# Mask turns moved between TensorE and the DMA, later row work, and a last block in two halves, in a two-layer graph attention kernel

**Profile.** The page is one execution under the profiler, slowest core; times in us unless marked ns, Lnnn a source line. Parts: engine busy times, 40 slices in busy tenths (PEclk is TensorE's granted clock), DMA queues, the critical chain, the costliest instruction groups (busy, mean ns, idle before and its releaser), DMA issues.

```text
span 502.0 us, 4770 instructions
## 1 busy us (share of the span) xinstructions
PE 486.2 (97%) x1335; PEld 231.4 (46%) x1335; DVE 429.8 (86%) x870; ACT 229.6 (46%) x404; POOL 136.2 (27%) x107
## 2 busy tenths in 40 slices
PE   8899999999999999999999999999999999999991
PEld 6545544444444444443444444444444444444440
DVE  5779899899968998699988998899979999799434
ACT  3777686668776786765652221113102300113132
POOL 1189995115101330013203460022101220031111
PEclk9999999999999999999999999999999999999996
DMA  8999999999999999999630000101110001001100
GB/s 301 385 356 390 349 293 359 376 330 342 330 339 378 348 349 259 355 376 351 198 117 1 21 22 0 43 1 42 42 42 1 29 14 42 1 1 42 42 22 22
DMA packets 73129, 91.72 MB, mean 183 GB/s; under 512 B 32585, under 2 KB 33166, under 8 KB 73102
## 3 DMA queue, kind: packets, MB, share of 16 engines
q1 hardware_dynamic: 69232, 84.10, 52.0%
q10 hardware_dynamic: 3870, 7.31, 4.1%
HBM read 79.83 MB, written 4.23 MB: 167 GB/s over the span
## 4 chain that ended last, share of the span: by engine, by line
PE 91%; DVE 6%; issue 1%; POOL 1%; ACT 0%; POOLq 0%; DVEq 0%; ACTq 0%
PE acc L1310 81%; PE turned L1227 3%; DVE weights L964 2%; DVE weights L960 2%; PE misc L1341 1%; PE acc L1292 1%; PE turned L1233 1%; PE misc L1329 1%; DVE agg L1061 0%; DVE rows L1006 0%; DVE rows L998 0%; PE acc L1250 0%; PE acc L1210 0%; DVE stats L1032 0%; PE acc L1216 0%
## 5 line engine op out<-in xcount | busy, mean ns | idle before, releaser
L1310 PE MATMUL acc<-weights,values 128*128 128x512 f32 x736 | 327.1, 593 | 1.5 <-DVE weights L964 0.9
L1310 PEld LDWEIGHTS acc<-weights,values 128*128 128x128 f32 x736 | 135.3, 190 | 156.5 <-issue 144.8
L964 DVE SCALAR_TENSOR_TENSOR weights<-r_rows,factor_t,mask_t 128x1024 f32<-128x1024 f32 x108 | 146.0, 1382 | 19.8 <-PE acc L1310 16.3
L1310 PE MATMUL acc<-mask_t,values 128*128 128x512 f32 x272 | 119.0, 592 | 0.0
L960 DVE SCALAR_TENSOR_TENSOR weights<-r_rows,factor_t,mask_t 128x1024 f32<-128x1024 f32 x76 | 94.2, 1278 | 8.2 <-PE acc L1310 7.0
L1310 PEld LDWEIGHTS acc<-mask_t,values 128*128 128x128 f32 x272 | 51.4, 190 | 63.1 <-issue 59.5
L597 ACT ACTIVATE mask<-adj_in 128x1024 fp8e4<-128x1024 int32 x72 | 72.1, 1049 | 7.9 <-PE acc L1310 7.1
L503 POOL TENSOR_TENSOR rstd<-variance,half_neg 128x4 f32<-128x4 f32 x16 | 28.8, 1801 | 165.0 <-DVE variance L1048 131.4
L591 ACT ACTIVATE mask_t<-adj_in 128x1024 fp8e4<-128x1024 int32 x48 | 52.4, 1138 | 13.1 <-PE acc L1310 11.1
L960 DVE SCALAR_TENSOR_TENSOR mask_t<-r_rows,factor_t,mask_t 128x1024 f32<-128x1024 f32 x36 | 46.4, 1330 | 1.7 <-PE acc L1310 1.7
L683 ACT ACTIVATE adj_in<-adj_in,shift_n,rstd 128x128 f32<-128x128 f32 x28 | 11.5, 482 | 74.0 <-DVE shift_n L1052 74.0
(11 more groups left out here) (166 smaller groups left out, 263.3 us busy)
## 6 DMA issues: line engine op xcount, KB each, us to landing
adj_in<-in_adj_dram SPq DMA_DIRECT2D x128, 512.0 KB, 6.3
mask_t<-in_L_gnn_inlayer_dram SPq DMA_DIRECT2D x8, 256.0 KB, 4.5
r_rows<-r_dram ACTq DMA_DIRECT2D x4, 512.0 KB, 6.4
x_dram<-rows ACTq DMA_DIRECT2D x8, 256.0 KB, 4.7
adj_in<-x_dram SPq DMA_DIRECT2D x8, 256.0 KB, 2.6
out_dram<-adj_in ACTq DMA_DIRECT2D x7, 256.0 KB, 2.0
mask_t<-in_x_dram SPq DMA_DIRECT2D x3, 512.0 KB, 6.5
values<-x_dram SPq DMA_DIRECT2D x6, 256.0 KB, 4.2
```

Of the source, the lines that this page charges most:

```text
L964: V.scalar_tensor_tensor(place_of(n), r_rows[:, seg % 2, :], factor_t[layer][:, jt:jt + 1], mask_bytes(g, q, k, 0, GROUP), ALU.max, ALU.mu ...
L1310: ins = mm(acc[seg % 2][b][:, :], values[:, jt, :], place_of(n)[:, b * BLOCK:(b + 1) * BLOCK], start=jt == 0, stop=jt == TILES - 1)
```

**Old kernel.**

| what | value |
|---|---|
| time, median of 3 | 502.04 us (501.24 to 503.87) |
| profiled execution | 503.79 us, span 502.0 us |
| TensorE busy | 486.2 us (97%) |
| VectorE busy | 429.8 us (86%) |
| ScalarE busy | 229.6 us (46%) |
| GpSimd busy | 136.2 us (27%) |
| chain that ended last | PE 91%, DVE 6% |

**Task.**

```python
# layer 0
h = inlayer2 @ W.T + b
logits = (h @ w1 + b1)[:, None] + (h @ w2 + b2)[None, :]
coefs = softmax(leaky_relu(logits, 0.01) - 1e9 * (adj <= 0), axis=-1)
x = layernorm(x + coefs @ x)
# layer 1
h = x @ W
e = leaky_relu((h @ a1)[:, None] + (h @ a2)[None, :], 0.2)
att = softmax(where(adj > 0, e, -1e12), axis=1)
x = layernorm(x + elu(att @ h))
```

**Patch.** The list of steps turned by DMA becomes 10, 11, 13, 14, ... 25, 26 and 28 to 31: 16 steps in place of 14. In layer 0 the second block of each group is added, shifted and scored at tiles 18, 21 and 28 of the next segment in place of 13, 16 and 23, its factors follow in a later turn of ScalarE's loop, and the first block is scored at tile 15 in place of 17. In the last segment `LAG` is 20, and the second block's products are cut into two halves of 256 columns with accumulators of their own; for the last 16 tiles all products of the first half come before those of the second. Each half is then kept, projected, divided and normalised by itself.

```diff
-    LAG = 16
-    BY_DMA = (8, 10, 12, 14, 16, 18, 20, 22, 24, 26, 28, 29, 30, 31)
+    LAG = 20
+    HALF_LAG = 16
+    BY_DMA = (10, 11, 13, 14, 16, 17, 19, 20, 22, 23, 25, 26, 28, 29, 30, 31)
...
             while len([1 for _, b in LAST_ORDER if b == 1]) < (i + 1) * (TILES - LAG) // TILES:
-                LAST_ORDER.append((len([1 for _, b in LAST_ORDER if b == 1]), 1))
-        LAST_ORDER += [(i, 1) for i in range(TILES - LAG, TILES)]
+                jt = len([1 for _, b in LAST_ORDER if b == 1])
+                LAST_ORDER += [(jt, 1), (jt, 2)]
+        for i in range(TILES - LAG, TILES - HALF_LAG):
+            LAST_ORDER += [(i, 1), (i, 2)]
+        LAST_ORDER += [(i, h) for h in (1, 2) for i in range(TILES - HALF_LAG, TILES)]
...
# ScalarE, the loop over chunks (n = 16 g + at)
-                if g >= 2 and at == 2:
+                if g >= 2 and at == 4:
                     store_r1(g - 2)
...
                     if at == 12:
-                        normalise(2 * g - 1)
-                    if at == 13:
                         make_factors(2 * g - 2)
                         if 2 * g >= X_BLOCKS:
                             load_resid(2 * g)
                     if at == 15:
-                        make_factors(2 * g - 1)
-                        if 2 * g >= X_BLOCKS:
-                            load_resid(2 * g + 1)
+                        normalise(2 * g - 1)
+                if (g >= 2 and at == 2) or n == CHUNKS - 1:
+                    done = g - 1 if n < CHUNKS - 1 else g
+                    make_factors(2 * done - 1)
+                    if 2 * done >= X_BLOCKS:
+                        load_resid(2 * done + 1)
...
# ScalarE, the end
+            keep_half(0)
+            act.wait_ge(y_made, BLOCKS - 2)
+            elu_half(0)
+            keep_half(1)
             act.wait_ge(shift_n_made, ALL)
-            A.activation(rows1[1][:, 0, :], rows1[1][:, 0, :], ACT.Identity, bias=shift_n[:, 0:1],
-                         scale=rstd[:, 0:1]).then_inc(normed_made, 1)
+            for s in range(2):
+                ins = A.activation(rows1[1][:, s, :], rows1[1][:, s, :], ACT.Identity, bias=shift_n[:, s:s + 1],
+                                   scale=rstd[:, s:s + 1])
+            ins.then_inc(normed_made, 1)
             act.wait_ge(normed_made, ALL)
-            act.dma_start(out_v[BLOCKS - 1][:, 0:D], rows1[1][:, 0, :]).then_inc(last_stored, 16)
+            act.dma_start(out_v[BLOCKS - 1][:, 0:2 * D], flat(rows1[1][:, 0:2, :])).then_inc(last_stored, 16)
+            elu_half(1)
...
# VectorE
-                    for b, (add_at, shift_at, score_at) in enumerate(((7, 10, 17), (13, 16, 23))):
+                    for b, (add_at, shift_at, score_at) in enumerate(((7, 10, 15), (18, 21, 28))):
...
                     ins = V.bn_stats(stats[:, s, :], rows1[1][:, s, :])
-            ins.then_inc(stats_made, 1)
-            moments_of_stats(ALL - 1)
-            shift_rows(ALL - 1)
+                ins.then_inc(stats_made, 1)
+                moments_of_stats(ALL - 1 + h, cols)
+                shift_rows(ALL - 1 + h, cols)
...
# TensorE
+            def last_products(jt, b):
...
+                pe.wait_ge(weights_ready, n + 1)
+                to, cols = ((acc[LAST % 2][0][:, :], slice(0, BLOCK)),
+                            (acc[LAST % 2][1][:, 0:BLOCK // 2], slice(BLOCK, 3 * BLOCK // 2)),
+                            (turned[0][:, 0:BLOCK // 2], slice(3 * BLOCK // 2, GROUP)))[b]
+                mm(to, values[:, jt, :], place_of(n)[:, cols], start=jt == 0, stop=jt == TILES - 1).then_inc(products_done, 1)
...
+                if (jt, b) == (TILES - HALF_LAG + 6, 2):
+                    pe.wait_ge(num_made, ALL - 1)
+                    project_last(0)
+            project_last(1)
```

More of the change, by code:

```diff
@@ L345, in gat_resnorm_pair_kernel, with done_piece @@
             while len([1 for _, b in LAST_ORDER if b == 1]) < (i + 1) * (TILES - LAG) // TILES:
-                LAST_ORDER.append((len([1 for _, b in LAST_ORDER if b == 1]), 1))
-        LAST_ORDER += [(i, 1) for i in range(TILES - LAG, TILES)]
+                jt = len([1 for _, b in LAST_ORDER if b == 1])
[3 more added lines that the diff above has]
+        LAST_ORDER += [(i, h) for h in (1, 2) for i in range(TILES - HALF_LAG, TILES)]
+        def done_piece(jt, b):
+            return LAST * TILES + LAST_ORDER.index((jt, b)) + 1
         def done_with(n):
             seg, jt = divmod(n, TILES)
-            return n + 1 if seg < LAST else LAST * TILES + LAST_ORDER.index((jt, 1)) + 1
+            return n + 1 if seg < LAST else done_piece(jt, 2)
         def done_block(e):
             seg, b = divmod(e, 2)
-            return (seg + 1) * TILES if seg < LAST else LAST * TILES + LAST_ORDER.index((TILES - 1, b)) + 1
+            return (seg + 1) * TILES if seg < LAST else done_piece(TILES - 1, b)
         block = ctx.enter_context(nc.Block())
@@ L444, in _ @@
             sp.wait_ge(last_normed, 1)
-            sp.dma_start(out_v[BLOCKS - 1][:, D:K * D], flat(rows1[1][:, 1:K, :])).then_inc(last_stored, 16)
+            sp.dma_start(out_v[BLOCKS - 1][:, 3 * D:K * D], rows1[1][:, 3, :]).then_inc(last_stored, 16)
             sp.wait_ge(out_stored[0], 16 * (BLOCKS // 2))
             sp.wait_ge(out_stored[1], 16 * (BLOCKS // 2 - 1))
-            sp.wait_ge(last_stored, 16 * 2)
+            sp.wait_ge(last_stored, 16 * 3)
         @block.gpsimd
@@ L554, in _ @@
                 G.tensor_tensor(piece, piece, flat(rows1[1][:, 2 * h:2 * h + 2, :]), ALU.add).then_inc(last_added, 1)
-            make_rstd(ALL - 1)
+                cols = slice(2 * h, 2 * h + 2)
+                pool.wait_ge(moments_made, ALL + h)
+                pool.wait_ge(normed_made, ALL - 1)
+                G.tensor_tensor(rstd[:, cols], variance[:, cols], half_neg[:, cols], ALU.pow).then_inc(rstd_made, 1)
         @block.scalar
@@ L824, in _, with keep_half, elu_half @@
                 normalise(e)
-            act.wait_ge(products_done, done_block(ALL - 1))
             act.wait_ge(agg_turned, ALL - 1)
[L829 to L833, removed]
+            def keep_half(h):
+                act.wait_ge(products_done, done_piece(TILES - 1, 1 + h))
+                A.activation(agg[:, h * BLOCK // 2:(h + 1) * BLOCK // 2], (acc[LAST % 2][1], turned[0])[h][:, 0:BLOCK // 2],
+                             ACT.Copy).then_inc(last_kept, 1)
+            def elu_half(h):
                 act.wait_ge(last_num_made, h + 1)
@@ L838, in _ @@
                     ins.then_inc(made, 1)
+            keep_half(0)
+            act.wait_ge(y_made, BLOCKS - 2)
+            elu_half(0)
+            keep_half(1)
             act.wait_ge(shift_n_made, ALL)
-            A.activation(rows1[1][:, 0, :], rows1[1][:, 0, :], ACT.Identity, bias=shift_n[:, 0:1],
-                         scale=rstd[:, 0:1]).then_inc(normed_made, 1)
+            for s in range(2):
+                ins = A.activation(rows1[1][:, s, :], rows1[1][:, s, :], ACT.Identity, bias=shift_n[:, s:s + 1],
+                                   scale=rstd[:, s:s + 1])
+            ins.then_inc(normed_made, 1)
             act.wait_ge(normed_made, ALL)
-            act.dma_start(out_v[BLOCKS - 1][:, 0:D], rows1[1][:, 0, :]).then_inc(last_stored, 16)
+            act.dma_start(out_v[BLOCKS - 1][:, 0:2 * D], flat(rows1[1][:, 0:2, :])).then_inc(last_stored, 16)
+            elu_half(1)
+            act.wait_ge(shift_n_made, ALL + 1)
+            A.activation(rows1[1][:, 2, :], rows1[1][:, 2, :], ACT.Identity, bias=shift_n[:, 2:3],
+                         scale=rstd[:, 2:3]).then_inc(normed_made, 1)
+            act.wait_ge(normed_made, ALL + 1)
+            act.dma_start(out_v[BLOCKS - 1][:, 2 * D:3 * D], rows1[1][:, 2, :]).then_inc(last_stored, 16)
         @block.vector
@@ L1034, in moments, with moments_of_stats @@
                 moments_of_stats(e)
-            def moments_of_stats(e):
+            def moments_of_stats(e, cols=slice(0, K)):
                 if e >= 1:
@@ L1039, in moments_of_stats, with shift_rows @@
                 dve.wait_ge(stats_made, e + 1)
-                V.tensor_tensor(mean_gap[:, :], stats[:, :, 1], stats[:, :, 4], ALU.subtract).then_inc(moments_step, 1)
-                V.tensor_tensor(squares[:, :], stats[:, :, 2], stats[:, :, 5], ALU.add).then_inc(moments_step, 1)
-                V.tensor_tensor(mean_twice[:, :], stats[:, :, 1], stats[:, :, 4], ALU.add)
+                V.tensor_tensor(mean_gap[:, cols], stats[:, cols, 1], stats[:, cols, 4], ALU.subtract).then_inc(moments_step, 1)
+                V.tensor_tensor(squares[:, cols], stats[:, cols, 2], stats[:, cols, 5], ALU.add).then_inc(moments_step, 1)
+                V.tensor_tensor(mean_twice[:, cols], stats[:, cols, 1], stats[:, cols, 4], ALU.add)
                 dve.wait_ge(moments_step, e * 4 + 1)
-                V.scalar_tensor_tensor(gap_share[:, :], mean_gap[:, :], 0.25, mean_gap[:, :], ALU.mult, ALU.mult).then_inc(moments_step, 1)
```

(48 more changed lines are left out.)

**After the run.** Slower: a run takes 2.0% more time than it did.

The changed kernel takes 512.62 us, median of 4 runs (509.26 to 514.89), against 501.73 us before (median of 4 runs). The ratio on record is 1.0197 with a 95% interval of 1.0148 to 1.0247; it is not quite the quotient of the two medians, which is 1.0217. The kernel is slower by 10 to 11 us; 501.0 us was forecast, with a range up to 502.8. The profiled execution took 514.89 us with a span of 513.1 us, 11.1 us more than the span before.

A forecast was written before the change was run, and what follows sets the result against it. TensorE was taken to bound the kernel: -1.8 us (mask turns) + 2.0 (new waits) - 0.4 (weights wait) - 0.8 (tail) + 0.2 (half-wide products) = about -0.8 us; 501.0 us was said, range 499.0 to 502.8.

The forecast's parts named there:

- the late adding spreads VectorE's work: At 238.64 us, TensorE's 0.54 us wait for weights may go as VectorE's work is spread: 0.4 us gained.
- TensorE bounds layer 0: From 80 to 200 us TensorE is always busy, VectorE idle 4 to 7 us per stretch; TensorE's instructions and waits count.
- A new wait at the turn of the row factors: At tile 30 TensorE waits about 1 us for late factors in the second and third segment, together 2 us.
- Four mask turns off TensorE: By-DMA steps go from 14 to 16, so four mask chunks of about 0.44 us leave TensorE: 1.8 us gained.
- The tail: From last product to end, 10.7 us in place of 11.5, as VectorE finishes the first half first: 0.8 us gained.
- Half-wide products: Products cut into halves in the last segment may cost 0.2 us in all.
- The strongest way to the other side: Factors come later still, TensorE waits 3 us in each of two segments: 505 us; slower by over 0.5% had 0.08.

**Why the prediction was wrong.**

**What made the kernel slower.** VectorE was told to score each group's first block behind tile 15 of the next segment in place of tile 17, and to add the second block at tile 18 in place of 13, while ScalarE's normalisation of the first block stayed in the same turn of its loop. VectorE came first and waited 3.34, 2.45 and 2.45 us. The second block's adding, 4.3 us, now follows three tiles behind that scoring, before VectorE has won back its lead of at most four tiles (6.9 us of products). So TensorE, which from 80 us on had only one wait of 0.54 us, waited 2.50, 1.96 and 2.50 us for weights in three segments, with 0.53 us more in the first of them. With the first block normalised one turn earlier, and nothing else altered, the kernel took 502.42 us in place of 512.62, and 0.30 us of those waits was left. So it is shown that the wait for the normalisation makes 10 us of the slowdown. With the old list of DMA turns in place of the new one it still took 515.29 us, with waits for weights of 1.96, 1.97 and 2.51 us. How the wait of VectorE came about is read from the traces, as no run moves only one of the two pieces. In the kernel before, the first block was normalised 0.9 us before VectorE ended the weights of tile 15, so scoring two tiles sooner needn't have waited by itself; with the adding of 4.3 us gone from tile 13, VectorE came too soon, by an estimate of up to 3.4 us.

**The step that failed.** The prediction said that the late adding spreads VectorE's work, so that a wait of 0.54 us for weights may go, for 0.4 us of gain. It looked at the amount of VectorE's work and its idle share, 4 to 7 us in 60, and not at which result each moved piece needs. Moving one block's adding later does spread the work, but it also brought VectorE sooner to the other block's scoring, which was itself moved two tiles up, ahead of its input. In place of a gain of 0.4 us stood 7.5 us of waits for weights.

**A cost that was left out.** The granted clock: 0.66 and 0.67 over the 5 us behind the two waits of 2.50 us, 1.7 us each, 3.4 us in all. The sum had counted each wait at its own length. (It also came to 0.8 us below the 502.04 us of the kernel before, which is 501.2 and not the 501.0 that was said; that changes nothing here.)

**What held.**
- TensorE bounds layer 0, and its waits carry the sum. They do: up to the row-factor turn of the fourth segment the kernel lags 11.7 us. Waits give 9.3 us more than before and the clock 3.4; four mask turns fewer take off 1.8, and 0.7 us stay unassigned.
- A new wait at the turn of the row factors, about 1 us in the second and in the third segment, 2 us together. Measured: 0.94 and 1.42 us, 2.36 together, and the factors did come behind a mask. The cost was put too low all the same. With the waits for weights mended, these two grew to 1.36 and 2.35 us in a profiled run, with the clock at 0.68 behind the longer one; and with the normalising earlier and this turn one tile later, the kernel took 499.26 us, 3.2 us less than with the normalising alone. That the changed kernel came so near 2 us is in part luck.
- Four mask turns off TensorE: its turning matmuls fell from 144 to 128, four chunks of four. Their 1.8 us are a count of turns times 0.44 us and were not measured by themselves, as waits lie over them; with both kinds of wait mended the kernel was 2.8 us faster than before, which leaves room for them and the tail.
- The tail, 10.7 us in place of 11.5, because VectorE stays with the first half until its shift. Measured 10.35: last product at 502.75, end at 513.1. VectorE made that shift at 504.54 and began the second half at 504.62.
- Half-wide products at 0.2 us, a figure without a working. The loss that they can have made is about 0.14 us: the kernel loses 0.6 us from the fourth segment's row-factor turn to the last product, of which 0.46 is a projection.
- The strongest way to the other side was named as 505 us, by later row factors. The outcome lay on that side, but by another wait, and beyond it.

The Trainium skill, "Perfetto Trace Analysis", section "Optimization Strategy", advises to look at the gaps of the engine that matters, to find the semaphore that ends each, and to let that dependency start sooner. Here it was two links back: TensorE's gap was ended by VectorE, whose own gap was ended by ScalarE. Starting ScalarE's normalisation sooner left at most 0.44 us of VectorE's wait for the first block and 0.30 us of TensorE's waits for weights.

**What to carry to other kernels.**

When a piece of work is moved to an earlier place in an in-order engine, look up when its input is ready on the other engine, in the trace of before, and count in the pieces that no longer stand in front of it; here the input had 0.9 us to spare until 4.3 us of other work was moved away. Then add up all that the feeding engine does, waits too, between two points where its lead is full, and compare it with the depth of the ring, not its busy share with the segment. Allow for a wait of TensorE of about 2 us or more to cost more than its length, until the trace shows that the clock held.

**What the runs showed of the hardware.**

The granted clock fell behind single waits of TensorE of 1.97 to 2.53 us in an engine that was otherwise busy nearly all the time: 0.66 and 0.67 over 5 us behind two waits of 2.50 us in the changed kernel, 0.68 behind a wait of 2.35 us with the normalising earlier, 0.66 behind waits of 1.97, 2.51 and 2.53 us with the old list of DMA turns. Such a mean lies between the two levels of 2.4 GHz (1.00) and 1.2 GHz (0.50); in the changed kernel the clock was 0.50 from 126 to 128 us. Behind two waits of 1.96 us no fall is seen: in the changed kernel the clock is 1.00 from 185 to 200 us, and with the old list of DMA turns it is 1.00 from 120 to 125 us. So near 2 us the length of the wait alone didn't settle it.

The Trainium skill, "TensorE: Matmul & The Clock Gate", section "HAM oscillation — how this bites in real kernels", tells of a kernel whose waits for data between bursts of matmuls drop the array to half its clock, so that each next burst starts slow and a wait costs more than its length. The trace agrees with that, at 1.7 us on top of a wait of 2.50 us. The waits that are drawn there are of about 3 to 5 us; here 1.97 to 2.53 us were enough, and the measurement decides.

Half-wide products in the last segment cost next to nothing: from the row-factor turn of the fourth segment to the last product the changed kernel loses 0.6 us, of which 0.46 us is the first half's projection, now put between the products.
